# Summing six selected units of tile 0 in pairs by accumulating SBUF transfers in a gated cross-attention kernel

**Trace summary.** One profiled execution on the slowest core, in us unless ns is written; L12 is line 12 of the kernel. 1 busy time (PEld: TensorE's weight loads), 2 busy tenths in 40 slices (PEclk: granted clock), 3 DMA queues, 4 the chain that ended last, 5 costly groups with the idle time before them and its releaser, 6 DMA issues.

```text
span 79.6 us, 1974 instructions; the slowest of 8 cores (79.0 to 79.6 us)
## 1 busy us (share of the span) xinstructions
PE 68.4 (86%) x551; PEld 55.3 (69%) x551; DVE 60.8 (76%) x278; ACT 44.3 (56%) x82; POOL 29.6 (37%) x44
## 2 busy tenths in 40 slices
PE   1997899887998998986893998999999499999870
PEld 1985679676797884665672662779876467998760
DVE  1463659888679885765899988997999899989740
ACT  0715365898689127366669879959999105500000
POOL 4525500060000021100399999994299930000000
PEclk9999999999999999999999999999999999999999
DMA  0739998993000000000000000000000000001001
GB/s 0 213 97 226 257 181 227 340 293 84 10 0 8 0 0 0 0 4 0 0 0 0 12 4 0 0 0 0 0 0 8 0 0 0 0 0 33 4 0 33
DMA packets 5408, 4.05 MB, mean 51 GB/s; under 512 B 277, under 2 KB 5014, under 8 KB 5398
## 3 DMA queue, kind: packets, MB, share of 16 engines
q1 hardware_dynamic: 5110, 3.80, 17.9%
q10 hardware_dynamic: 288, 0.13, 0.6%
HBM read 3.80 MB, written 0.13 MB: 49 GB/s over the span
## 4 chain that ended last, share of the span: by engine, by line
PE 41%; DMA 15%; issue 9%; POOL 9%; SPq 7%; ACT 7%; DVE 7%; DVEq 0%; ACTq 0%; POOLq 0%
DMA down_in<-in_L_ffn_expert_down 15%; PE work L698 9%; POOL weight L392 4%; PE summed L698 4%; PE ring L682 3%; PE ring L685 3%; PE ring L713 3%; PE summed L728 2%; PE summed L713 2%; PE work L505 2%; DVE top L1303 2%; PE ring L520 2%; ACT mask L988 1%; PE ring L638 1%; ACT mask L994 1%
## 5 line engine op out<-in xcount | busy, mean ns | idle before, releaser
L792 ACT ACTIVATE weight<-ring 128x1024 f32<-128x1024 f32 x8 | 8.1, 1026 | 6.0 <-PE ring L685 6.0
L376 POOL TENSOR_TENSOR weight<-sim 128x1024 f32<-128x1024 f32 x6 | 11.3, 1911 | 0.0
L1367 DVE SCALAR_TENSOR_TENSOR weight<-ring,theta,weight 128x1024 f32<-128x1024 f32 (+1 forms) x9 | 10.2, 1160 | 1.1 <-ACT weight L792 0.9
L698 PE MATMUL summed<-ident,weight 128*128 128x128 f32 x64 | 8.2, 273 | 1.1 <-POOL weight L392 1.1
L698 PEld LDWEIGHTS summed<-ident,weight 128*128 128x128 f32 x64 | 7.4, 141 | 2.4 <-issue 1.3
L698 PE MATMUL work<-ident,weight 128*128 128x128 f32 x64 | 7.9, 274 | 0.2
L698 PEld LDWEIGHTS work<-ident,weight 128*128 128x128 f32 x64 | 7.1, 141 | 1.0 <-issue 0.6
L418 PE MATMUL summed<-warm_in 128*128 128x128 bf16 x51 | 5.0, 266 | 1.6 <-DVE warm_in L1036 1.6
L796 ACT ACT_TABLE_LOAD x4 | 5.1, 1283 | 2.2 <-DVE warm_in L1036 2.1
L327 POOL TENSOR_TENSOR rstd<-var_eps,mhalf 128x1 f32<-128x1 f32 x2 | 1.2, 603 | 13.4 <-DVE var_eps L1084 13.4
L418 PEld LDWEIGHTS summed<-warm_in 128*128 128x128 bf16 x51 | 4.5, 124 | 1.8 <-issue 1.6
(11 more groups left out here) (235 smaller groups left out, 172.4 us busy)
## 6 DMA issues: line engine op xcount, KB each, us to landing
wq_in<-in_L_ffn_wq SPq DMA_DIRECT2D x2, 512.0 KB, 9.6
down_in<-in_L_ffn_expert_down SPq DMA_DIRECT2D x1, 512.0 KB, 11.8
up<-in_L_ffn_expert_up SPq DMA_DIRECT2D x1, 512.0 KB, 12.3
ffn_in<-in_L_ffn_w_gate SPq DMA_DIRECT2D x1, 256.0 KB, 5.6
ffn_in<-in_L_ffn_w_up SPq DMA_DIRECT2D x1, 256.0 KB, 5.9
ffn_in<-in_L_ffn_w_down SPq DMA_DIRECT2D x1, 256.0 KB, 5.8
keys_in<-in_L_ffn_keys SPq DMA_DIRECT2D x1, 256.0 KB, 6.8
xin<-in_x SPq DMA_DIRECT2D x1, 128.0 KB, 3.1
```

Source lines behind the costliest of these rows:

```text
L376: tt(weight[:, u, :].rearrange("p (i j) -> p i j", j=NK), half[:, 0, :].unsqueeze(2).broadcast_to([P, NK, NK]), half[:, 1, :].unsqueeze(1) ...
L698: last = mm(sums[t][:, c, :], weight[:, u, c * P:(c + 1) * P], ident[:], start=(at == 0 and c % 4 == 0), stop=(at == HEADS - 1 and c % 4 = ...
L792: cp = lambda o, i: nc.scalar.activation(o, i, ACT.Copy)
L1367: stt(w[:, part], source[:, part], theta[:, t, h:h + 1], w[:, part], ALU.is_ge, ALU.mult).then_inc(selected, 1)
```

**Old kernel.**

| | before |
|---|---|
| median time | 82.33 us |
| the profiled execution's own time | 81.27 us |
| its span on the slowest core | 79.6 us |
| TensorE busy | 68.4 us (86%) |
| VectorE busy | 60.8 us (76%) |
| ScalarE busy | 44.3 us (56%) |
| GpSimd busy | 29.6 us (37%) |
| granted TensorE clock | 1.000 |
| share of TensorE in the chain that ended last | 41% |
| share of GpSimd in it | 9% |

**Reference program.**

```python
sim = jnp.einsum('bthpd,hkpd->pbthk', q, keys)
s1, i1 = jax.lax.top_k(sim[0], K)              # K = 16 of 32 keys
s2, i2 = jax.lax.top_k(sim[1], K)
all_scores = (s1[..., :, None] + s2[..., None, :]).reshape(B, T, HEADS, K * K)
final_scores, pk = jax.lax.top_k(all_scores, K)
final_idx = jnp.take_along_axis(all_idx, pk, axis=-1)
hidden = jnp.einsum('btd,bthkd->bthk', x_norm, expert_down[final_idx])
hidden = jax.nn.gelu(hidden, approximate=False) * jax.nn.relu(final_scores)
out = jnp.einsum('bthk,bthkd->btd', hidden, expert_up[final_idx])
```

**Modification.** Each of the units 2, 4 and 6 of tile 0 has its neighbour (3, 5, 7) added to it by a transfer from SBUF to SBUF that accumulates into its destination. The transfers are issued from GpSimd's queue. TensorE turns 2, 4, 6, 0, 1 in tile 0. Its order changes too: the pair scores of 6 and 7 and the hidden units 2 and 3 come ahead of the first `sum_head`.

```diff
+JOINED = {2: 3, 4: 5, 6: 7}
-SUM_ORDER = ((2, 3, 4, 5, 6, 7, 0, 1), (12, 13, 8, 9, 10, 11, 14, 15))
+SUM_ORDER = ((2, 4, 6, 0, 1), (12, 13, 8, 9, 10, 11, 14, 15))
...
+            def join(u):
+                pool.wait_ge(selected, chosen(JOINED[u]))
+                pool.dma_start(weight[:, u, :], weight[:, JOINED[u], :], accum_op=ALU.add).then_inc(joined[u], 16)
...
             candidates(1)
+            join(2)
             gate_scale()
             pairs(10)
+            join(4)
+            join(6)
             masked(0)
             tail_candidates(1)
             masked(1)
...
@@ sum_head
+                elif u in JOINED:
+                    pe.wait_ge(joined[u], 16)
...
             pe.wait_ge(selected, chosen(2))
             pairs(5)
+            pe.wait_ge(selected, chosen(3))
+            pairs(6)
+            pe.wait_ge(selected, chosen(4))
+            pairs(7)
+            pe.wait_ge(selected, chosen(5))
+            hidden_units(2)
+            hidden_units(3)
+            pe.wait_ge(selected, chosen(6))
+            pairs(12)
             pe.wait_ge(hidden_ready, 2)
             sum_head(2)
-            pe.wait_ge(selected, chosen(3))
-            pairs(6)
-            sum_head(3)
-            pe.wait_ge(selected, chosen(4))
-            pairs(7)
+            pe.wait_ge(selected, chosen(7))
+            pairs(13)
             sum_head(4)
-            sum_head(5)
-            hidden_units(2)
-            hidden_units(3)
             sum_head(6)
-            pairs(12)
-            sum_head(7)
-            pairs(13)
             sum_head(0)
             sum_head(1)
             sum_head(12)
...
@@ weigh
-                dve.wait_ge(head_summed, HEADS if t == 0 else UNITS + j // 2)
+                dve.wait_ge(head_summed, len(SUM_ORDER[0]) if t == 0 else len(SUM_ORDER[0]) + HEADS + j // 2)
```

More of the change, by code:

```diff
@@ L249, in flamingo_core @@
             "gate_rstd_ready", "xn_turned", "xnT_ready"))
+        joined = {u: sem(f"joined{u}") for u in JOINED}
         minus_theta_ready, mask_above, mask_ready, pool_selected = map(sem, (
@@ L698, in sum_head @@
                     last = mm(sums[t][:, c, :], weight[:, u, c * P:(c + 1) * P], ident[:],
-                              start=(at == 0 and c % 4 == 0), stop=(at == HEADS - 1 and c % 4 == 3),
+                              start=(at == 0 and c % 4 == 0), stop=(at == len(SUM_ORDER[t]) - 1 and c % 4 == 3),
                               is_transpose=True, skip_group_check=True)
```

**Effect.** Slower: a run takes 3.4% more time than it did.

| | before | after |
|---|---|---|
| median time | 81.82 us (4 runs, 81.29 to 82.77) | 84.48 us (4 runs, 84.39 to 85.72) |
| ratio | | 1.0335, 95% interval 1.0246 to 1.0424 |
| the profiled execution's own time | 81.27 us | 84.54 us |
| its span on the slowest core | 79.6 us | 83.0 us |
| spans of its cores | 79.0 to 79.6 us | six from 80.8 to 81.7 us, two of 82.9 and 83.0 us |

The change makes the kernel slower by 3.35%. There are two losses on top of each other: a core at the full clock is about 1.8 us longer than before, and in each run two or three of the eight cores, at a lower granted clock, are some 1.7 us longer still and set the time.

A forecast was written before the change was run, and what follows sets the result against it. The prediction took the hand-over from GpSimd's second masked product to TensorE to bound the kernel before; with the change, a late last transfer adds 1.7 us and GpSimd 0.3: 82.33 + 1.7 + 0.3 = 84.3 us, range 82.3 to 88.0.

The forecast's parts named there:

- What bounds the stretch is the hand-over from GpSimd's second masked product to TensorE: Before the change, TensorE waits 1.09 us for that product, ready at 62.58, then turns unit 1; moving that start moves the end.
- Three operands fewer on TensorE end nothing sooner by themselves: Three turned operands, about 3 x 1.0 us, lie ahead of TensorE's wait; removing them lengthens it, masks at most 0.7 us earlier.
- Three issues at 1.1 us shift the masked products by 0.7 us: On GpSimd, ahead of the masked products: 3.3 us of issues against a 2.59 us gap delays products and tail candidates 0.7 us.
- The last transfer is issued near 57 and lands at 62: Unit 7 is selected at 56.39, issue about 57; 5 us assumed for 512 KB behind another 512 KB.
- Units 6, 0 and 1 stand behind it, 1.7 us more than before: After the last landing TensorE turns three units (3 x 0.95), not one, ending near 65.5 instead of 63.8 us.
- A few tenths more for GpSimd, 2.0 us in sum: The late TensorE end hides GpSimd's 0.7 us delay except 0.3 us; with 1.7 us this is added to 82.33.
- The other side: Cheap GpSimd issues and transfers landing before 60 bring masks and everything behind them 0.7 us earlier: 81.6 us; no separate chance.
- The fit of the Trainium skill: For transfers issued from GpSimd: 2.0 us plus bytes over 436e3, an estimate of 3.2 us for each of the three.

**Why the time came out where it did, and what the prediction had right and wrong.**

**The main cause.** The third accumulating transfer lands too late, and TensorE had been given three units to turn behind it. It was issued at 56.5 us and landed at 62.91 us, as late as the second masked product (62.73) for which TensorE waited before the change; behind that point stood 24 turnings, 2.81 us, where there had been 8. Without the third transfer, and with units 6 and 7 turned one by one ahead of unit 4, the kernel took 81.06 us; with plain copies of the same bytes, which land before 59.9 us, 81.30 us; the changed kernel took 84.48 us and the one before 81.82. A core at the full clock loses 1.8 us this way. The second cause sits on top: in the waits for the transfers TensorE's clock fell to 0.50 on two of the eight cores of the execution with a trace, the 24 turnings took 4.14 and 4.43 us there, and these cores set the time. Over four runs 9 of 32 core records had a mean clock below 0.99, against 7 of 200 before. Filling two of the waits with idle matmuls brought 84.48 down to 83.33 us with all 32 at the full clock.

Point by point, against a forecast of 84.3 us and a measured 84.48. That the two are so close is in part luck: the forecast started from 82.33 us, the median of three executions of the kernel before, where four gave 81.82, and added 2.0 us where 2.66 were measured.

- *What bounds the stretch is the hand-over from GpSimd's second masked product to TensorE.* Right for the kernel before; in the changed one the third transfer took its place. With units 3, 5 and 7 left out and no transfers, TensorE's wait for that product grew from 1.08 to 1.66 us.
- *Three operands fewer on TensorE end nothing sooner by themselves; only the masks come, at most, 0.7 us earlier.* The mechanism was right and the first half slightly too strict: that kernel took 81.15 us, 1.2% under before (0.3 to 2.1%), with the first masked product, and TensorE at tile 1, 0.54 us earlier. That is a fifth of the 2.6 us that three units cost TensorE (0.87 us each in a row, where the forecast took 1.0).
- *Three issues at 1.1 us shift the masked products by 0.7 us.* Wrong. The issues show as 0.97 and 2.02 us (two), but the next operation starts before their recorded end. Counted from the selection of unit 2, the first masked product began at 9.18 us, against 8.95 in the kernel without transfers and 9.49 before: the issues cost 0.2 us, and the earlier masks gave more than that back. What was not foreseen is that GpSimd's operations ended later with three transfers out: 2.8 us for 2.37. Three transfers into buffers that nobody read, added to the kernel before, made a full-clock core 0.6 us longer, and the time went to 83.21 us, 1.8% over before, with 12 of 80 core records below the full clock; what lowers the clock there was not shown.
- *The last transfer is issued near 57 and lands at 62.* The mis-sized term: 5 us were taken, 6.45 us measured. The three transfers queue: TensorE's three waits for them ended 3.0 and 2.6 us apart (57.44, 60.42 and 63.05 us), and each keeps the DMA engines busy for 2.8 us, as the share of 10.0% of 83.0 us says. The issue came half a microsecond earlier than forecast, so the landing missed by 0.9 us.
- *Units 6, 0 and 1 stand behind it, 1.7 us more than before.* The units are right, the sum is not. Three units of 0.95 us from the forecast's landing at 62 end at 64.9, 1.1 us later than before, and not at 65.5. The measured 1.7 us (2.81 us for the three) came about because the transfer landed 0.9 us later than forecast; that the 1.7 fits is luck. Turning unit 6 last, so that only two units stand there, gave 1.0 us back on a full-clock core and 82.06 us in all.
- *A few tenths more for GpSimd, 2.0 us in sum.* This is the step that failed. A full-clock core took 1.8 us longer, which leaves about 0.1 us for this term beside the 1.7. What came on top was TensorE's clock, 1.15 us by the kernel with the waits filled, for which the forecast has no term: the profile before showed 1.000 on all cores, and this was carried on through three new waits.
- *The other side: transfers that land before 60 us give 81.6 us.* This was the right condition. The plain copies met it, with 81.30 us. With two accumulating transfers TensorE waited for the first alone, and the time was 81.06 us.
- *The fit of the Trainium skill (DMA: Bandwidth & Descriptors, "Anatomy of one DMA — SWDGE (gpsimd) path"), an estimate of 3.2 us for 512 KB.* The plain copies agree: 3.1 us in the median from issue to landing. The accumulating ones do not: 4.64 us for the first, in the kernel with two of them, and 6.45 us for the third, behind two others.

**What to carry to other kernels.**

Work taken off an engine ahead of a wait is worth nothing until the wait moves; ask instead how much is left to do when the last of all releases arrives, and put what is ready early into the wait. Price a transfer that accumulates by its measured share of the DMA engines and not by its bytes alone, and several of them in a row as a queue. When a change adds waits to TensorE, look at the granted clock of every core and not of one, since a fall on two of eight sets the time.

**What the runs showed of the hardware that was not expected.**

- An accumulating SBUF to SBUF transfer of 512 KB keeps the 16 DMA engines busy for 2.8 us, a plain copy of the same bytes for 1.3 us (8.3 and 3.9 us for three). Its issue on GpSimd shows as about 1.0 us, that of the copy as 0.53 to 0.74 us.
- GpSimd's operations ended later with three accumulating transfers out: a product of 2.37 us showed as 2.8 us and one of 0.62 as 1.07 us, while they started at the same distances as before (59.94 - 57.02 = 2.92 us; 60.19 - 57.24 = 2.95 us before). The ends are not an artefact of the profile: VectorE, which waits for the second of these, started 0.20 us behind its shown end both before and after. With two transfers these showed 2.36 and 0.63 us, with plain copies 2.38 and 0.63 us. A sum that GpSimd ran behind the first accumulating issue ended later with two transfers too, 2.12 us for 1.91. Why the third transfer brings so much more stays open.
- TensorE's clock fell to 0.50 after waits of 1.25, 1.15 and 1.48 us on one core and of 1.42, 1.04 and 1.56 us on another, and kept to 1.00 on a third core of the same execution with waits of 1.23, 1.15 and 1.48 us. With 14 and 22 small matmuls in two of the waits no core of 32 fell.
- A mean clock of 0.979 does not say where the clock fell: with unit 6 turned last, a core with this mean had its fall near 14 us of its span, in code that the change does not touch.
